# Retention and expert layer on eight cores: bulk loads placed inside SyncE's step list, two entry evictions exchanged, all orders planned anew

## The chip, the cores and the metric

The kernel runs on the 8 cores of one Trainium2 chip, as one program with other data on each core. The metric is the device time in microseconds of the slowest core; no core waits for another inside the program. The median of the runs before is 161.69 us (three runs: 160.11, 161.69 and 162.13).

## The reference

The input x has 2048 tokens of 128 channels. Everything is float32.

```python
xn = layernorm(x)
# retention branch, two layers i, 16 heads of 8 channels
p = layer_norm(h, ln1[i]) @ proj_w[i] + proj_b[i]        # q, k, v, xo
scores = (q @ k.T) * D                                   # D: causal decay per head
ret = (scores @ v) * silu(xo)
h = h + ret @ reto_w[i] + reto_b[i]
h = h + gelu(layer_norm(h, ln2[i]) @ ffn1_w[i] + ffn1_b[i]) @ ffn2_w[i] + ffn2_b[i]
# after two layers: layer_norm(h, lnf)
# expert branch on xn: softmax gate, the best 2 of 8 experts (256 wide), and a shared one (512 wide)
y = sum_e cw[:, e] * ((silu(xn @ w1[e].T + b1[e]) * (xn @ w3[e].T + b3[e])) @ w2[e].T + b2[e])
out = x + retention(xn) + y + shared(xn)
```

## The kernel before, in words

Every core computes 256 of the 2048 output tokens (its own), but layer 0 of the retention branch for all tokens that may precede them. The tokens lie in 4 blocks t of 512, processed in the order 0, 1, 3, 2; block 3 (`LAST`) holds the core's own tokens in its second half. Layer 1 and the expert branch run for the own tokens alone. Activations lie channels by tokens, `[128, 512]`.

The work is cut into steps with names such as `q.1.0` (the q projection of block 1 in layer 0), and each engine has a written list of steps (`PE`, `ACT_STEPS`, `DVE`, `POOL`, `SP`). An engine works its list strictly in order. A step of the same name on several engines is the same piece of work: TensorE makes a product into a PSUM bank (the digit behind the slash in `PE`), another engine evicts it, and the counts on which they wait are worked out from the lists. The steps that matter here:

- `warm.n`: a product of zeros (L986) into the retention bank, which nothing reads.
- `stats.t`, `var.t`, `norm.t`: mean and variance of a block's raw tokens on VectorE (L765 to L772), the reciprocal root on GpSimd (L518, two instructions a block), the normed rows on VectorE (L785). `spread.t.0`: TensorE turns the normed rows (L1025), ScalarE evicts them with gain and bias as `rows_n`.
- `base.t`, `centre.t`: ScalarE norms the block for the residual in place (L602), TensorE turns it (L1014), ScalarE evicts it to `xT`.
- `q`, `k`, `x`, `v` (L1034, L1042): the four projections. `turn_k`: k turned (L1068). `kv`: chunk states (L1090), summed up by a scan on VectorE.
- `score.t.l.g` (L1104), `pv` (L1125), `inter` (L1139), `gated`, `reto` (L1149): the retention. A score step needs `q_heads`, a copy of q with each head in rows of its own. SyncE makes it: in its step `q` it waits for ScalarE's eviction of q and issues four transfers inside the on-chip memory (L469, 64 KB each). Its step `v` issues two transfers (L478) that hand v to the other half of the rows.
- `turn_r`, `spread.t.2`, `ffn1` (L1157), `ffn2` (L1165): the second norm and the feed-forward part; ScalarE evicts `ffn1` with Gelu. `kvtok`, `kvs`: key and value sums of layer 1.
- `up.u.k` (L1193) and `down.u` (L1203): expert u, from the weights `unit_s`, a ring of 3; ScalarE evicts `up` with Silu (L679), VectorE multiplies. SyncE's step `down.u` waits for the product `down.u` and then loads expert u + 3.
- `centre_w`, `fold`, `fold_ffn`, `fold_rows`: weights and biases put in shape once a layer.

All bulk loads are on SyncE's queue. Before its first step SyncE issues, in this order: half of block 0, the first weights of layer 0, the blocks 1, 3 and 2, `decays`, the other weights of layer 0 (576 KB), expert 0, `small_2` (508 KB of constants), the first weights of layer 1, expert 1, the other weights of layer 1 (576 KB), expert 2. ScalarE's queue issues the other half of block 0, the constants `small_0` and `small_1`, the own tokens and `b2`.

Both in `stats` and in the steps of SyncE the wait comes ahead of the step's work and holds all that stands behind it:

```python
elif kind == "stats":
    t = step[1]
    dve.wait_ge(s_x[t], 16)
```

## Time and profile before

| | us |
|---|---|
| median of three runs | 161.69 |
| profiled execution, device time | 159.58 |
| its span on the slowest core (core 4) | 157.5 |
| spans of cores 1, 4 and 7 | 157.5, 157.5, 157.0 |
| spans of the other five | 154.5 to 155.4 |
| TensorE busy in the span | 148.0 |
| VectorE, ScalarE, GpSimd busy | 88.2, 82.4, 48.7 |

The device time of the profiled execution is 2.1 us above its longest span, and the median of the runs is 2.1 us above the device time. "PEclk" in the profile is the clock granted to TensorE as a share of 2.4 GHz: 1.00 is 2.4 GHz, 0.50 is 1.2 GHz.

### The profile page before, as it was taken

What the parts mean: (1) busy time and instruction counts of PE and PEld (TensorE: products, weight loads), DVE (VectorE), ACT (ScalarE), POOL (GpSimd) and SP (SyncE); (2) the same over time, 40 slices, a digit from 0 to 9 for tenths busy, and PEclk for the clock granted to TensorE, in tenths of its full rate; (3) what the DMA queues carried; (4) which work ended last, traced back from release to release, by engine and by line L of the source; (5) the groups of instructions that cost most, each with busy time, mean ns of one, the idle gap of its engine ahead of it and who ended that gap; (6) DMA issues with size and microseconds to landing.
All of it is one profiled execution on the core that took longest, in us unless ns stands there. A gap on an engine that the chain in (4) does not pass through costs nothing.

```text
span 157.5 us, 5661 instructions; the slowest of 8 cores (154.5 to 157.5 us)
## 1 busy us (share of the span) xinstructions
PE 148.0 (94%) x2340; PEld 103.4 (66%) x2340; DVE 88.2 (56%) x237; ACT 82.4 (52%) x189; POOL 48.7 (31%) x66
## 2 busy tenths in 40 slices
...
GB/s 111 188 291 317 305 242 66 58 28 58 35 40 4 17 54 4 67 4 4 4 6 0 6 99 5 100 0 4 2 0 37 27 11 100 104 93 29 179 0 33
DMA packets 5672, 10.77 MB, mean 68 GB/s; under 512 B 904, under 2 KB 2192, under 8 KB 5648
## 3 DMA queue, kind: packets, MB, share of 16 engines
...
q14 instruction: 6, 0.05, 0.1%
HBM read 7.93 MB, written 0.13 MB: 51 GB/s over the span
## 4 chain that ended last, share of the span: by engine, by line
PE 89%; DMA 6%; SPq 1%; DVE 1%; ACT 1%; issue 1%
PE banks L1193 11%; PE banks L1157 10%; PE banks L1165 10%; PE banks L1104 8%; PE banks L1034 7%; PE banks L986 6%; PE banks L1125 6%; DMA q_heads<-qT 6%; PE banks L1203 6%; PE banks L1051 5%; PE banks L1139 3%; PE banks L1211 3%; PE banks L1149 3%; PE banks L1025 2%; PE banks L1090 2%; PE banks L1001 1%
## 5 line engine op out<-in xcount | busy, mean ns | idle before, releaser
L870 DVE TENSOR_TENSOR scores<-banks,decays_s 128x512 f32<-128x512 f32 x27 | 17.0, 684 | 7.8 <-PE banks L1104 7.8
L1193 PE MATMUL banks<-xT,unit_s 128*128 128x256 f32 x80 | 19.8, 382 | 0.0
L545 POOL TENSOR_TENSOR scores<-scores,decays_s 128x512 f32<-128x512 f32 x9 | 11.5, 1274 | 24.7 <-ACT scores L577 24.7
L1165 PE MATMUL banks<-gelus,layer_s 128*128 128x512 f32 (+1 forms) x40 | 18.7, 556 | 0.0
L1157 PE MATMUL banks<-rows_n,layer_s 128*128 128x512 f32 (+1 forms) x40 | 17.5, 564 | 0.0
L577 ACT ACTIVATE gelus<-banks,biases 128x512 f32<-128x512 f32 (+1 forms) x20 | 12.3, 644 | 9.8 <-PE banks L1157 9.6
L679 ACT ACTIVATE silus<-banks,small 128x256 f32<-128x256 f32 x20 | 9.5, 473 | 14.2 <-PE banks L1193 13.0
L1104 PE MATMUL banks<-q_heads,kT 32*64 32x128 f32 x576 | 12.6, 310 | 4.4 <-DMA q_heads<-qT 4.4
L1193 PEld LDWEIGHTS banks<-xT,unit_s 128*128 128x128 f32 x80 | 14.6, 190 | 2.2 <-issue 0.5
L577 ACT ACTIVATE scores<-banks 128x512 f32<-128x512 f32 x9 | 5.4, 598 | 19.2 <-PE banks L1104 19.2
L1034 PE MATMUL banks<-rows_n,layer_s 128*128 128x512 f32 (+1 forms) x30 | 15.1, 604 | 0.0
L1104 PEld LDWEIGHTS banks<-q_heads,kT 32*64 32x64 f32 x576 | 10.1, 149 | 6.6 <-issue 6.1
L614 ACT ACTIVATE banks<-banks 128x128 f32<-128x128 f32 x34 | 9.0, 264 | 10.1 <-PE banks L1211 10.1
L526 POOL TENSOR_SCALAR var_eps<-square_sums 128x4 f32<-128x4 f32 (+1 forms) x10 | 1.9, 194 | 39.0 <-ACT banks L614 28.3
L935 DVE SCALAR_TENSOR_TENSOR hidden<-banks,small,silus 128x256 f32<-128x256 f32 x20 | 9.6, 479 | 5.9 <-ACT silus L679 5.8
L539 POOL TENSOR_TENSOR q_decayed<-qT,small 128x512 f32<-128x512 f32 (+1 forms) x5 | 5.8, 1160 | 18.4 <-PE banks L1139 15.8
L986 PE MATMUL banks<-zeros 128*128 128x512 f32 x16 | 10.0, 775 | 1.4 <-DVE zeros L965 1.4
L1203 PE MATMUL banks<-unit_s,hidden 128*128 128x128 f32 x80 | 10.8, 278 | 0.3 <-DVE hidden L935 0.3
L1125 PEld LDWEIGHTS banks<-scores,v_heads 128*32 128x32 f32 x576 | 8.5, 110 | 4.0 <-issue 4.0
L1203 PEld LDWEIGHTS banks<-unit_s,hidden 128*128 128x128 f32 x80 | 10.2, 192 | 1.3 <-issue 0.9
L557 POOL TENSOR_TENSOR k_group<-kv_tok,small 128x256 f32<-128x256 f32 x8 | 5.8, 726 | 15.9 <-DVE kv_tok L906 15.5
L1157 PEld LDWEIGHTS banks<-rows_n,layer_s 128*128 128x128 f32 x40 | 7.0, 190 | 5.1 <-issue 4.6
...
## 6 DMA issues: line engine op xcount, KB each, us to landing
unit_s<-in_units SPq DMA_DIRECT2D x10, 384.0 KB, 3.3
...
res<-in_x SPq DMA_DIRECT2D x3, 256.0 KB, 8.8
layer_s<-in_layer_w SPq DMA_DIRECT2D x2, 256.0 KB, 9.3
...
decays_s<-in_decays SPq DMA_DIRECT2D x1, 256.0 KB, 9.9
```

What stands on the lines that cost most here:

```text
L545: pool.tensor_tensor(mine, mine, over(decays_s[:, QUADS - 1], 2 * SIDES), ALU.mult).then_inc(masked.sem, 1)
L577: return act.activation(to, source, func, **more).then_inc(made.done[made.bank(step, j)], 1)
L870: taken(step, r, dve.tensor_tensor(scores[:, score_slot(step), r], p, over(decays_s[:, r], 2 * SIDES), ALU.mult))
L935: taken(step, 0, dve.scalar_tensor_tensor(out=hidden[:, u % 2, k, :], in0=bank(step)[:, OWN:2 * OWN], scalar=col("b3")[:, b:b + 1], in1=si ...
L986: done(pe.matmul(ret[:], zeros[:, 0:P], zeros[:], start=True, stop=True))
L1034: done(pe.matmul(to[:, c], weight(kind, l), normed(("spread", t, w))[:, c], start=True, stop=True))
L1104: ins = pe.matmul(to, kT[quad(r), n, at], q_heads[quad(r), n, half * PAIR:(half + 1) * PAIR, at], start=True, stop=True, skip_group_check= ...
L1125: ins = pe.matmul(ret[quad(r), tokens(2 * g + i, a)], v_heads[:, n, a, 2 * g + i, r, j * QP:(j + 1) * QP], scores[:, slot, r, i * SIDES + ...
L1157: done(pe.matmul(to[:, c], weight("ffn1", l, f), normed(("spread", t, w))[:, c], start=True, stop=True))
L1165: done(pe.matmul(to, weight("ffn2", l, f), gelus[:, n, f, c], start=(f == 0), stop=(f == FFN - 1)))
L1193: ins = pe.matmul(to[:, n * OWN:(n + 1) * OWN], unit_s[:, u % UP_RING, a:a + P], xnT, start=True, stop=True)
L1203: ins = pe.matmul(tile_of(to, i if u < UNITS - 1 else 0), tile_of(hidden[:, u % 2, k], i), unit_s[:, u % UP_RING, (4 + k) * P:(5 + k) * P] ...
```

## The change

1. The loads from block 2 on stand in SyncE's step list, and are issued when the list reaches them. Only block 0, the first weights, the blocks 1 and 3 and `decays` are issued ahead of it. `load.x.2` is the list's first step, now behind `decays`. The weights and constants come behind the steps `q.0.0` and `v.0.0`, some of them behind `q.1.0` and `v.1.0`, and the last weights of layer 1 behind `q.3.0` and `v.3.0`.
2. On ScalarE `spread.0.0` stands ahead of `base.0`, which now follows `spread.1.0`.
3. TensorE's list has 6 steps `warm` where it had 8: one instead of three between `spread.0.0` and `q.0.0`.
4. The lists of all engines have another order, with other banks. Every other step is still there once on each engine.

```diff
 PE = """
-    warm.0 warm.1 warm.2 warm.3 cbias/0 warm.4 spread.0.0/1 warm.5 warm.99 warm.6 q.0.0/2 k.0.0/3 centre.0/4 v.0.0/5
+    warm.0 warm.1 warm.2 warm.3 cbias/0 warm.98 spread.0.0/1 warm.99 q.0.0/2 v.0.0/3 k.0.0/4 x.0.0/5 turn_k.0.0/6
...
-    score.3.1.1/0651 kv.3.1/43 down.2/2 up.3.0/0 up.4.1/1 pv.3.1.1 down.3/6 inter.3.1 up.4.0/5 reto.3.1/3 up.5.0/4
+    turn_r.2.1/1 down.0/3 up.2.1/6 kvtok.2.1/0 kvtok.2.0/2 up.2.0/4 down.1/5 up.3.0/1 up.3.1/3 kvs.2.0/0 kvs.2.1/2 down.2/6
+    kv.3.1/45 down.3/1 up.4.1/0 inter.3.1 up.4.0/2 reto.3.1/3 up.5.0/6 turn_r.3.3/4 up.5.1/5 down.4/1 up.6.0/0 spread.3.3/3
...
 ACT_STEPS = """
-    fill.4 fill.5 base.0 spread.0.0 q.0.0 k.0.0 centre.0 spread.1.0 v.0.0 spread.3.0 x.0.0 q.1.0 score.0.0.0 q.3.0
+    fill.4 fill.5 spread.0.0 q.0.0 k.0.0 x.0.0 v.0.0 spread.1.0 base.0 score.0.0.0 q.1.0 k.1.0 spread.3.0 v.1.0 x.1.0 q.3.0
...
 SP = """
-    q.0.0 v.0.0 q.1.0 v.1.0 q.3.0 v.3.0 q.2.0 v.2.0 down.0 down.1 v.3.1 q.3.1 down.2 down.3 down.4 down.5 down.6
+    load.x.2 q.0.0 v.0.0 load.weights.0.1 load.unit.0 q.1.0 v.1.0 load.unit.1 load.unit.2 load.weights.1.0 load.small.2
+    q.3.0 v.3.0 load.weights.1.1 q.2.0 v.2.0 q.3.1 v.3.1 down.0 down.1 down.2 down.3 down.4 down.5 down.6
 """
...
             load_x(1)
             load_x(LAST)
-            load_x(2)
             sp.dma_start(decays_s[:], decays.rearrange("p (r n) -> p r n", r=QUADS)).then_inc(s_decays, 16)
-            load_weights(0, 1)
-            load_unit(0)
-            sp.dma_start(small_s[2][:], small_3).then_inc(s_small[2], 16)
-            load_weights(1, 0)
-            load_unit(1)
-            load_weights(1, 1)
-            load_unit(2)
             for step in ORDER_OF["sp"]:
+                if step[0] == "load":
+                    kind, n = step[1], step[2:]
+                    if kind == "x":
+                        load_x(*n)
+                    elif kind == "weights":
+                        load_weights(*n)
...
```

SyncE's instructions at the start of the program, before and in the change (`layer_s` are weights, 128x512 the first and 128x1152 the other ones of a layer; `res` are the blocks of x; `unit_s` is an expert):

```order
L434 DMA res<-in_x 128x512 x3
L448 DMA decays_s<-in_decays 128x512
L438 DMA layer_s<-in_layer_w 128x1152
L441 DMA unit_s<-in_units 128x768
L451 DMA small_2<-in_small_3 128x1016
L438 DMA layer_s<-in_layer_w 128x512
L441 DMA unit_s<-in_units 128x768
L438 DMA layer_s<-in_layer_w 128x1152
L441 DMA unit_s<-in_units 128x768
L469 DMA q_heads<-qT 32x512 x4
```

```order
L434 DMA res<-in_x 128x512 x2
L447 DMA decays_s<-in_decays 128x512
L434 DMA res<-in_x 128x512
L471 DMA q_heads<-qT 32x512 x4
L480 DMA v_turned<-v_tok 64x512 x2
L438 DMA layer_s<-in_layer_w 128x1152
L441 DMA unit_s<-in_units 128x768
L471 DMA q_heads<-qT 32x512 x4
L480 DMA v_turned<-v_tok 64x512 x2
L441 DMA unit_s<-in_units 128x768 x2
```

Seven loads moved from in front of the first `q_heads` transfers to behind them, and block 2 moved behind `decays`.

VectorE at the start, from `cbias` (the copy to `centred_b`) on, before and in the change. In both lists a group of BN_STATS, BN_AGGR and two TENSOR_SCALAR is one step `stats`; by the lists they are `stats.1`, `stats.3`, `stats.2` before, and `stats.2`, `stats.1`, `stats.3` in the change, of which the last group is shown:

```order
L765 BN_STATS stats<-res 128x6 x4
L768 BN_AGGR mean_var<-stats 128x2 x4
L771 TENSOR_SCALAR var_eps<-mean_var 128x4
L772 TENSOR_SCALAR var_eps<-mean_var 128x4
L785 TENSOR_SCALAR norm_tok<-res,mean_var,rstd 128x128 x8
L806 TENSOR_TENSOR v_tok<-banks,small 128x512
L827 TENSOR_TENSOR k_tok<-banks,small 128x512
L745 TENSOR_REDUCE row_sums<-layer_s 128x5
L746 SCALAR_TENSOR_TENSOR layer_s<-row_sums,layer_s 128x640
```

```order
L767 BN_STATS stats<-res 128x6 x4
L770 BN_AGGR mean_var<-stats 128x2 x4
L773 TENSOR_SCALAR var_eps<-mean_var 128x4
L774 TENSOR_SCALAR var_eps<-mean_var 128x4
L808 TENSOR_TENSOR v_tok<-banks,small 128x512
L778 SCALAR_TENSOR_TENSOR base_shift<-mean_var,rstd 128x4
L787 TENSOR_SCALAR norm_tok<-res,mean_var,rstd 128x128 x4
L829 TENSOR_TENSOR k_tok<-banks,small 128x512
L787 TENSOR_SCALAR norm_tok<-res,mean_var,rstd 128x128 x4
```

`norm.1` stood directly behind the three steps `stats`; now the eviction of `v.0.0` and a `shift` stand between, and `stats.2` leads the three.

ScalarE where the feed-forward steps of blocks 0 and 1 meet the first experts, before and in the change (gelus are `ffn1`, silus are `up`, and a line ACT_TABLE_LOAD is a load of ScalarE's function table):

```order
L577 ACT_TABLE_LOAD
L577 ACTIVATE gelus<-banks,biases 128x512
L679 ACT_TABLE_LOAD
L679 ACTIVATE silus<-banks,small 128x256 x4
L577 ACT_TABLE_LOAD
L577 ACTIVATE gelus<-banks,biases 128x512 x2
```

```order
L579 ACTIVATE gelus<-banks,biases 128x512 x2
L681 ACT_TABLE_LOAD
L681 ACTIVATE silus<-banks,small 128x256
L579 ACT_TABLE_LOAD
L579 ACTIVATE gelus<-banks,biases 128x512
L681 ACT_TABLE_LOAD
L681 ACTIVATE silus<-banks,small 128x256
L579 ACT_TABLE_LOAD
L579 ACTIVATE gelus<-banks,biases 128x512 x2
L616 ACTIVATE banks,square_sums<-banks 128x128 x4
L681 ACT_TABLE_LOAD
L681 ACTIVATE silus<-banks,small 128x256
```

Four Silu evictions stood together between two table loads; three of them now stand singly between Gelu evictions, with five loads.

## Rows read from the trace of the kernel before

**Rows 1.** The page: the chain of waits by engine.

```profile
PE 89%; DMA 6%; SPq 1%; DVE 1%; ACT 1%; issue 1%
```

**Rows 2.** The view of waits, TensorE: waiting line <- releaser, total us, times, longest.

```profile
PE banks L1104 <- DMA q_heads<-qT: 4.4, 1, 4.4
...
PE banks L1025 <- DVE norm_tok L785: 1.1, 1, 1.1
```

**Rows 3.** Chain of waits in order of time: start us, us, what.

```profile
9.41 2.58 PE banks L986 x6
...
26.64 2.00 PE banks L1034 x2
...
39.72 0.44 PE banks L1068 x4
40.16 0.86 PE banks L1034 x2
...
85.11 1.03 PE banks L1125 x64
...
98.07 0.89 PE banks L1203 x8
```

**Rows 4.** Timeline of TensorE: start us, us, instructions, xcount (two a matmul), idle before.

```profile
13.98 1.06 PE L1042 MATMUL banks<-layer_s,rows_n 128*128 128x128 f32 x8
```

**Rows 5.** View of DMA, issues of single stretches: KB each, us to landing (x1, x2, decays).

```profile
res<-in_x SPq DMA_DIRECT2D x1, 256.0 KB, 7.3
...
res<-in_x SPq DMA_DIRECT2D x1, 256.0 KB, 9.7
...
decays_s<-in_decays SPq DMA_DIRECT2D x1, 256.0 KB, 9.9
```

**Rows 6.** Timeline of SyncE's queue: start us, us of issuing, xcount.

```profile
1.63 1.38 SPq L434 DMA_DIRECT2D res<-in_x  x3
3.05 0.61 SPq L448 DMA_DIRECT2D decays_s<-in_decays  x1
...
13.66 2.46 SPq L469 DMA_DIRECT2D q_heads<-qT  x4
```

**Rows 7.** Timeline of VectorE.

```profile
10.96 0.87 DVE L765 BATCH_NORM_STATS2 stats<-res 128x6 f32<-128x128 f32 x4 [0.24 <-DMA res<-in_x]
...
12.42 0.86 DVE L765 BATCH_NORM_STATS2 stats<-res 128x6 f32<-128x128 f32 x4
...
13.92 2.12 DVE L785 TENSOR_SCALAR norm_tok<-res,mean_var,rstd 128x128 f32<-128x128 f32 x4
...
16.98 0.68 DVE L806 TENSOR_TENSOR v_tok<-banks,small 128x512 f32<-128x512 f32 x1
17.58 0.67 DVE L827 TENSOR_TENSOR k_tok<-banks,small 128x512 f32<-128x512 f32 x1
```

**Rows 8.** Timeline of GpSimd: q's decay product.

```profile
14.69 1.26 POOL L539 TENSOR_TENSOR q_decayed<-qT,small 128x512 f32<-128x512 f32 x1
```

**Rows 9.** Busy time by stretch, core 4, then core 0; PEclk behind the busy times.

```profile
25.00:30.00 5.00, 5.00 (x74) 3.53 (x59) 3.06 (x6) 1.70 (x3) 1.27 (x1) 0.50 0.05 17
30.00:35.00 5.00, 5.00 (x136) 3.96 (x136) 1.62 (x6) 2.35 (x6) 0.22 (x1) 0.62 0.26 56
...
25.00:30.00 5.00, 5.00 (x88) 3.30 (x80) 3.22 (x8) 3.13 (x6) 1.27 (x1) 0.75 0.20 43
```

**Rows 10.** Timeline of ScalarE: a table load between two evictions.

```profile
57.15 0.69 ACT L577 ACTIVATE gelus<-banks,biases 128x512 f32<-128x512 f32 x1
57.86 1.28 ACT L679 ACT_TABLE_LOAD   x1
59.15 2.15 ACT L679 ACTIVATE silus<-banks,small 128x256 f32<-128x256 f32 x4
```

**Rows 11.** The page's groups of instructions: the squares of `turn_r` on ScalarE.

```profile
L614 ACT ACTIVATE banks<-banks 128x128 f32<-128x128 f32 x34 | 9.0, 264 | 10.1 <-PE banks L1211 10.1
```

**Rows 12.** View of DMA, 85 to 158 us: loads of experts 3 to 9.

```profile
unit_s<-in_units SPq DMA_DIRECT2D x7, 384.0 KB, 3.1
```

More of the change, by code:

```diff
@@ L80 @@
-    up.0.1/6 kv.1.0/32 turn_k.2.0/4 v.2.0/1 ffn1.0.0.2/6 ffn1.0.0.3/4 ffn2.0.0.0/0 ffn1.0.0.1/1 inter.1.0 kv.2.0/56
-    ffn2.0.0.1 reto.1.0/2 pv.3.0.0 score.2.0.0/3415 turn_r.1.2/6 pv.3.0.1 x.2.0/2 ffn2.0.0.2 kv.3.0/35 spread.1.2/4
-    ffn2.0.0.3 centre.2/6 gate/1 inter.3.0 ffn1.1.0.0/2 ffn1.1.0.1/3 ffn1.1.0.3/5 ffn1.1.0.2/4 ffn2.1.0.0/6 reto.3.0/1
-    ffn2.1.0.1 pv.2.0.0 turn_r.3.2/0 ffn2.1.0.2 cw_turn/2 ffn2.1.0.3 acc/5 score.2.0.1/3410 spread.3.2/2 down.0/6
-    turn_r.0.1/5 fold.1/0 pv.2.0.1 ffn1.3.0.3/3 ffn1.3.0.0/4 inter.2.0 ffn1.3.0.2/1 down.1/2 reto.2.0/5 kvtok.0.1/6
@@ L90 @@
-    turn_r.3.3/0 up.5.1/2 down.4/1 up.6.0/6 spread.3.3/3 up.6.1/5 ffn1.3.1.0/0 ffn1.3.1.3/4 ffn1.3.1.1/2 ffn1.3.1.2/1
-    down.5/3 ffn2.3.1.0/6 up.7.1/5 ffn2.3.1.1 down.6/0 ffn2.3.1.2 up.7.0/1 ffn2.3.1.3 up.8.1/2 turn_r.3.4/3 up.8.0/4
-    down.7/0 up.9.0/5 up.9.1/6 down.8/1 down.9/2 last/4
+    warm.0 warm.1 warm.2 warm.3 cbias/0 warm.98 spread.0.0/1 warm.99 q.0.0/2 v.0.0/3 k.0.0/4 x.0.0/5 turn_k.0.0/6
+    spread.1.0/0 kv.0.0/12 score.0.0.0/4356 q.1.0/0 v.1.0/1 k.1.0/2 spread.3.0/6 x.1.0/0 turn_k.1.0/1 q.3.0/2 v.3.0/6
@@ new lines @@
+    kv.1.0/01 centre.0/2 fold_ffn.0/4 centre.1/3 pv.0.0.0 score.0.0.1/5201 k.3.0/6 centre.3/4 fold.1/3 spread.2.0/5
+    score.1.0.0/2043 turn_k.3.0/6 up.0.1/1 fold_rows.1/2 pv.0.0.1 q.2.0/3 inter.0.0 v.2.0/0 score.1.0.1/5462 k.2.0/1
+    pv.1.0.0 turn_k.2.0/3 reto.0.0/2 pv.1.0.1 kv.2.0/05 turn_r.0.2/1 x.3.0/4 inter.1.0 kv.3.0/63 spread.0.2/2 reto.1.0/0
+    x.2.0/5 score.3.0.0/1436 turn_r.1.2/0 ffn1.0.0.0/5 ffn1.0.0.3/2 ffn1.0.0.1/1 pv.3.0.0 ffn2.0.0.0/6 spread.1.2/4
+    ffn2.0.0.1 score.3.0.1/0351 ffn1.1.0.0/2 ffn1.1.0.2/4 up.0.0/0 ffn2.1.0.0/1 pv.3.0.1 ffn1.1.0.3/3 inter.3.0 up.1.0/2
@@ L104 @@
 DVE = """
-    stats.0 norm.0 cbias shift.0 stats.1 stats.3 stats.2 norm.1 norm.3 v.0.0 turn_k.0.0 centre_w.0 norm.2 v_turn.0.0
-    score.0.0.0 v.1.0 fold_ffn.0 fold_rows.1 shift.3 shift.2 score.0.0.1 shift.1 centre_w.1 v_turn.1.0 kv.0.0 turn_k.1.0
-    v.3.0 gated.0.0 score.1.0.0 reto.0.0 v_turn.3.0 score.1.0.1 turn_k.3.0 score.3.0.0 spread.0.2 score.3.0.1 up.0.0 up.0.1
-    turn_k.2.0 up.1.0 v.2.0 up.1.1 kv.1.0 v_turn.2.0 gated.1.0 kv.2.0 reto.1.0 score.2.0.0 kv.3.0 spread.1.2 gate ffn2.0.0.0
@@ L109 @@
-    gated.3.0 reto.3.0 choose ffn2.1.0.0 acc score.2.0.1 spread.3.2 down.0 fold.1 gated.2.0 down.1 reto.2.0 kvtok.0.1
-    kvtok.0.0 kvs.0.1 spread.2.2 kvs.0.0 ffn2.3.0.0 kvtok.1.0 ffn2.2.0.0 kvs.1.0 kvtok.1.1 kvtok.3.1 kvtok.3.0 spread.3.1
-    fold_ffn.1 kvs.1.1 kvs.3.0 v_turn.3.1 kvtok.2.1 kvtok.2.0 up.2.1 kvs.2.1 up.2.0 kvs.2.0 up.3.1 score.3.1.1 kv.3.1 up.3.0
-    down.2 up.4.1 down.3 gated.3.1 reto.3.1 up.4.0 up.5.0 up.5.1 down.4 spread.3.3 up.6.0 up.6.1 down.5 down.6 up.7.1
-    ffn2.3.1.0 up.7.0 up.8.1 up.8.0 down.7 turn_r.3.4 up.9.0 up.9.1 down.8 down.9 last
+    stats.0 norm.0 cbias stats.2 stats.1 stats.3 v.0.0 shift.0 norm.1 turn_k.0.0 norm.2 kv.0.0 norm.3 v_turn.0.0 v.1.0
```

48 lines of the change are left out of this document (30 added, 18 removed).

## The prediction

> **What bounds the kernel.** I read the page's chain first [rows 1]: TensorE holds 89% of the way to the end and transfers 6%. The waits of TensorE say where it stands still [rows 2]: 4.4 us for `q_heads` and 1.1 us for the normed rows of block 1; the only others are for the zeros in the first two us and 0.3 us at the last expert. From about 25 us to 153 us it has none. So from there on the time is the sum of its products, and a new order can't win anything but only lose; what can be won lies ahead of 25 us.
>
> The 4.4 us. SyncE issued the first `q_heads` from 13.66 us on, and the last of them was issued at 15.5 us [rows 6]; TensorE could start `score.0.0.0` only at 24.63 us, 9 us later, because that queue still had 3 MB of loads in front.
>
> The third term is the clock. After that wait the clock granted to TensorE is 0.50 (1.2 GHz) in 25 to 30 us and 0.62 in 30 to 35 on core 4 [rows 9]. A share of 0.62 in 5 us is 3.8 us at 0.5, so the core ran slow until 33.8 us, from 24.63 on 9.2 us of work, which at 2.4 GHz would have been 4.6: the loss is 4.6 us. The projection `q.3.0` shows it, 2.00 us against 0.86 for the same product later [rows 3]. Core 0 had 0.75 in 25 to 30 us [rows 9], slow until 27.5 us, and lost about 1.7; that is the 3 us by which the spans in the table differ. The slowest core counts.
>
> **The change, part by part.** Both kernels are alike until `spread.0.0` ends at 9.41 us, since nothing ahead of it moves but the eviction.
>
> Zero products. Before, three follow `spread.0.0`: 2.58 us [rows 3]. One is left, 0.86 us. ScalarE no longer does `base.0` first, so the rows of `spread.0.0` are out about 0.8 us after 9.41, under the zero product that is left. `q.0.0` then starts at 10.27 us instead of 11.99.
>
> The products until the next wait. In the change: q 0.87, v 1.06, k 0.86, x 0.86, `turn_k` 0.44 [rows 3, 4] make 4.1 us, so TensorE reaches `spread.1.0` at 14.4 us.
>
> `q_heads`. SyncE issues it at about 12 us (q evicted 1.7 us sooner), ends the four issues at 14.5 us, and only block 2 and `decays` are in front. The 4.4 us wait goes.
>
> What is late next: the normed rows of block 1. VectorE now opens with `stats.2`, and holds `stats.1`, whose block is there at 1.63 + 7.3 = 8.9 us [rows 5, 6], until block 2 lands. Before, block 2 (the third of the three issues, at 2.55) landed at 12.3 us and `decays` behind it at 12.95 [rows 5, 6]. In the change block 2 is behind `decays`. Bounds: 12.95 us if the last of the two still lands there; 10.9 us, where the load ahead of them landed (the wait that ends at 10.96, [rows 7]), if with nothing behind them both come at once. I take 12.2 us, near the upper end, since the queue in the rows delivers in its order.
>
> From that landing: three `stats` of 1.48 us (start to start, [rows 7]) are 4.45; `v.0.0` 0.60 (start to start) and the shift 0.08; then `norm.1`. That takes 2.12 us in the rows and not 1.1, since one of its four instructions was held while GpSimd multiplied q [rows 7, 8]. In the change GpSimd has two `var` steps ahead of that product and starts it some 5.5 us after the landing, again inside `norm.1`, so I keep 2.12 (1.1 is the other bound). Together 7.25 us: `spread.1.0` starts at 12.2 + 7.25 = 19.45 us, a wait of 5.05 us.
>
> First sum: time of TensorE between 9.41 us and the end of the last early wait that isn't its own products. Before 2.58 + 1.1 + 4.4 = 8.1 us. After 0.86 + 5.05 = 5.9. Gain 2.2 us; at the bounds of the landing 1.4 and 3.5 us, and 1 more without the held instruction.
>
> About that landing: the Trainium skill ("DMA: Bandwidth & Descriptors", Latency and other measured facts) says that a lighter load on HBM makes a transfer's fixed cost smaller. By this rule block 2 would come near the lower bound, and the first sum would be 3.5. No row before shows block 2 without loads behind it.
>
> After that wait. `kv.0.0` waits some 0.2 us for `turn_k` evicted (0.60 [rows 7]); `score.0.0.0` follows at about 20.5 us, its `q_heads` there since about 17. I followed the lists by hand up to `score.0.0.1`: VectorE has `score.0.0.0` masked about 1.5 us ahead of `pv.0.0.0`. The other weights of layer 0 are issued behind `v.0.0`, at about 18.5 us. 576 KB, half as much again as an expert that lands in 3.1 us [rows 12], are there at about 23, and `centre_w.0` comes at 25. `small_2` and the three loads ahead of it are 1.5 MB, issued from about 26 us on (behind v of block 1); at the rate of the start, 3 MB in the 11 us from 12.95 to about 24, they are there at about 32, four us ahead of `fold_rows.1`'s eviction. I cost the moved loads at nothing; if the cover of 2 us were gone, each us late there would be one us of VectorE and a part of it of TensorE.
>
> The clock. A wait of 5 us is as long as the one after which all cores fell, so it falls again; the lower bound of the cost is 0, if the wait is under 4 us and the clock holds. What follows is other work: before, two projections, then turns and one-column products (`spread.2.0`, `fold_ffn.0`, `fold_rows.1`) ran while core 4 was still slow; now q, v, k, x of block 1 and q, v of block 3 follow. Core 0 came back during a projection. Upper bound 4.6 us as before, near one 1.7. Since the worst of eight cores counts I take 3.0, between them. Gain 1.6 us.
>
> Later parts. Three more table loads on ScalarE, 1.28 each [rows 10]. The dense place: from `ffn1.1.0.2` made to `up.1.1` out, five loads (6.4), three Silu (0.5 each), four Gelu (0.69 each) [rows 10], four squares (1.1) [rows 11] and VectorE's 0.5 are 12.2 us. TensorE has 13 products of 0.86 there, a `pv` of 1.03, an `inter` of about as much, and a `turn_r` and a `spread` of at least 0.44 [rows 3], 14.2 us, before it needs that bank. Hidden, with 2.0 us to spare (1.3 at `ffn2.1.0.1`). Experts: `down.0` now stands 4.3 us of products ahead of `up.3.0` (four at 0.86 and a `down` at 0.89 [rows 3]), and lets SyncE load expert 3, which takes 3.1 [rows 12]. Hidden with about a us; so are experts 4 and 5. The rest changes places at 0, with at most 1.5 us for small waits in the range.
>
> Sum: 2.2 + 1.6 = 3.8 us. The profiled execution's 159.58 becomes 155.8. The median of the runs is 2.1 above it, so I forecast 157.9 for the median.
>
> **Rivals.**
>
> A, the early wait is short: block 2 lands by 11 us, TensorE waits under 4 us, and the clock holds on most cores. For it: `stats.3` found its block at 10.96 us with all loads behind it. Against: a wait of 3.8 us is left. Gain 3.4 + 2.6 to 4.6: 6 to 8 us off the median, 153.7 to 155.7.
>
> B, no net change: block 2 at 12.95 us and the clock as slow as long as before on one of eight cores. Gain 1.4 or less: 160.3 to 161.7. For it: three of eight cores had the long slow stretch.
>
> C, slower: ScalarE's five table loads. If each held ScalarE for twice the 1.28 us, its stretch would be 12.2 + 6.4 = 18.6 us against 14.2, TensorE would wait 4.4 us in mid kernel, and the clock would fall again, up to 4.6 more. With 3.8 gained that is up to 5.2 slower: 166.9. Waits begin at 0.4 us more a load; the sign turns where wait and clock together pass 3.8 us. Against: between the Gelu and the Silu there are 1.3 us in all [rows 10]. The Trainium skill ("ScalarE: Activation LUTs", What ACT_TABLE_LOAD costs) gives 1.28 us for the load, as here, and a drain of 1.38 us with every switch, 2.66 in all; by that C is what would happen. The trace has no such drain between those rows.
>
> D, the change doesn't do what it says: `q_heads` still waits in the queue, behind block 2. By 14.5 us that load has landed at either bound; 0.02.
>
> **Chances.** Forecast (gain 1.4 to 6): 0.60. A 0.12. B with D 0.15. C, and other new waits of its kind, 0.13. Two per cent is 3.2 us, about what a measurement can tell; the forecast's own cases lie above that in about two of three. Faster by over 2%: 0.39 + 0.12 = 0.51. Within: 0.21 + 0.15 = 0.36. Slower by over 2%: 0.13. Range 153.8 (A) to 161.6 (B with no gain).
>
> **What would show it.** In the waits of TensorE the row for `q_heads` gone, and one for `norm_tok` at `spread.1.0` of 3.7 to 5.8 us from about 14.4 us on. VectorE standing before `stats.2` until 11 to 13 us, for a transfer. `q.0.0` at 10.3 us. `norm.1` of 2.1 us. PEclk at 0.5 for 3 to 7 us from 18 on. ScalarE with 15 table loads and no wait of TensorE for it. I am wrong if TensorE waits over 0.5 us anywhere behind 25 us, or if block 2 lands outside the bounds.

## The result, and the profile after

The changed kernel took **163.57 us** in the median of 5 runs (162.38 to 164.01), the kernel before 161.41 beside it (159.9 to 162.13): a ratio of 1.019, 95% interval 1.014 to 1.024. It is slower beyond the noise; whether by as much as 2% the interval leaves open. Every ratio here compares only executions in the faster of two states that an execution can be in, while the medians are of all of them. I had forecast 157.9, in a range of 153.8 to 161.6. The profiled execution took 163.11 us, with a span of 161.3 on its slowest core, core 1; before that span was 157.5.

The waits of TensorE after, core 1 (columns as in [rows 2]):

```profile
PE banks L1027 <- DVE norm_tok L787: 4.6, 1, 4.6
PE banks L1127 <- issue: 2.6, 2, 2.2
...
PE banks L1141 <- issue: 0.5, 1, 0.5
PE banks L1205 <- DVE hidden L937: 0.3, 1, 0.3
PE banks L1106 <- issue: 0.2, 1, 0.2
```

The row for `q_heads` of [rows 2] is gone and the one for `norm_tok` has come, as forecast. Three rows of another kind are new: waits at L1127 (scores by values), L1141 (product with the carried state) and L1106 (scores) whose releaser is `issue`, which means that the engine waited for nothing that the profile shows. The one at L1106 is a short wait of 0.17 us at 21.40 us, in the early part; the other two rows are the subject of what follows. The timelines of TensorE and VectorE give the places (start us, us, instructions, in brackets the idle time before):

```profile
19.32 1.09 PE L1027 MATMUL banks<-small,norm_tok 128*128 128x128 f32 x4 [4.64 <-DVE norm_tok L787]
...
33.08 0.98 PE L1127 MATMUL banks<-scores,v_heads 128*32 128x64 f32 x55
36.27 0.48 PE L1127 MATMUL banks<-scores,v_heads 128*32 128x64 f32 x9 [2.21 <-issue]
36.68 2.01 PE L1106 MATMUL banks<-q_heads,kT 32*64 32x128 f32 x64
```

```profile
12.02 0.87 DVE L767 BATCH_NORM_STATS2 stats<-res 128x6 f32<-128x128 f32 x4 [3.80 <-DMA res<-in_x]
...
17.09 2.08 DVE L787 TENSOR_SCALAR norm_tok<-res,mean_var,rstd 128x128 f32<-128x128 f32 x4
```

The reader is to see two things. First, the early part is what I had worked out: on this core block 2 is there at 12.02 us (12.2 forecast; 10.92 to 11.82 us on the other seven), `norm.1` is 2.08 us long (2.12), and TensorE waits 4.64 us (5.05), against [rows 7]. Second, at 34 us TensorE stops *inside* a step: 55 of the 64 short matmuls of `pv.0.0.0`, then 2.21 us of nothing, then the other 9. All operands of that step were there: in the kernel every wait of a `pv` step stands ahead of its first matmul. On all eight cores the gap stands behind the same 55 matmuls; it is 0.2 to 2.2 us long.

Busy time by stretch, core 1 (granted clock third from the right, then the share of the DMA engines and GB/s; compare [rows 9]):

```profile
15.00:20.00 5.00, 0.68 (x4) 0.71 (x4) 4.93 (x20) 1.79 (x4) 5.00 (x6) 0.82 0.28 67
20.00:25.00 5.00, 4.83 (x132) 3.24 (x132) 3.67 (x13) 2.92 (x6) 1.66 (x2) 0.50 0.64 200
25.00:30.00 5.00, 5.00 (x28) 3.30 (x27) 3.73 (x7) 3.55 (x7) 1.72 (x2) 0.99 0.20 66
30.00:35.00 5.00, 4.06 (x141) 3.57 (x140) 4.15 (x12) 5.00 (x13) 0.00 (x0) 1.00 0.79 217
35.00:40.00 5.00, 3.73 (x75) 2.58 (x75) 1.20 (x2) 1.08 (x3) 1.11 (x2) 0.53 0.40 149
40.00:45.00 5.00, 4.94 (x85) 4.05 (x84) 1.60 (x5) 2.82 (x6) 1.42 (x3) 0.79 0.62 158
```

Before, the clock granted to TensorE fell once, to 1.2 GHz. Here it falls twice on core 1: behind the wait for `norm_tok`, which it does on all eight cores, and again at the gap, which it does on cores 1, 2 and 4, whose gaps are 2.2, 1.4 and 1.1 us. In the stretch of the gap the DMA engines are 0.79 busy. SyncE's queue says with what, and the list of loads in 24 to 45 us when they landed (KB each, us from issue to landing):

```profile
26.11 2.35 SPq L471 DMA_DIRECT2D q_heads<-qT  x4
28.51 1.20 SPq L480 DMA_DIRECT2D v_turned<-v_tok  x2
29.75 1.06 SPq L441 DMA_DIRECT2D unit_s<-in_units  x2
30.86 0.43 SPq L438 DMA_DIRECT2D layer_s<-in_layer_w  x1
31.33 0.69 SPq L458 DMA_DIRECT2D small<-in_small  x1
```

```profile
unit_s<-in_units SPq DMA_DIRECT2D x2, 384.0 KB, 6.4
...
small<-in_small SPq DMA_DIRECT2D x1, 508.0 KB, 7.4
```

These are the moved loads, 1.5 MB, on their way from 30 to 39 us, over the gap. A unit that loads alone takes 3.1 us [rows 12], here 6.4.

**The sum on core 1**, against 157.5 us. Zero products and early waits: 8.1 us before, 0.87 + 4.64 + 0.17 = 5.7 now, a gain of 2.4. First clock fall: slow from 19.3 to about 25.1 us, 5.8 us that hold 2.9 us of work, so a loss of 2.9 instead of 4.6, a gain of 1.7. Together 4.1, where I had 3.8. Against that: the waits of the kind `issue` behind the early part, 2.6 + 0.5 = 3.1 (the 0.2 at L1106 is the 0.17 already counted; 0.34 of the 2.6 and the 0.5 come late, at 56 and 60 us); the second clock fall, slow from 36.27 to about 42.1 us, a loss of 2.9; and the clock once more, late in the kernel. The chain of waits in order of time (start, us, what) shows the last:

```profile
144.15 1.76 PE banks L1159 x8
...
147.28 1.05 PE banks L1195 x4
...
150.45 1.05 PE banks L1195 x4
...
153.15 0.86 PE banks L1195 x4
```

The same product takes 1.05 us at 147 and 150 us and 0.86 at 153; the granted clock was 0.81 on all eight cores for a time that began between 143 and 148 us. From 146.81 to 152.93 us the eight rows of the chain are 6.14 us where they would be 5.19 at the full clock: 1.0 us. In all 4.1 - 3.1 - 2.9 - 1.0 = -2.9, against the measured -3.8; 0.9 us are not accounted for.

### The profile page after: what moved, and what is told of

It reads as the page before. It is cut to its first block, busy times and chain, and to the rows that moved or that the text cites. A ratio compares the mean times of both kernels' runs of the same rounds, so it can differ in the third digit from the quotient of the medians.

```text
span 161.3 us, 5657 instructions; the slowest of 8 cores (154.6 to 161.3 us)
## 1 busy us (share of the span) xinstructions
PE 148.2 (92%) x2336; PEld 102.9 (64%) x2336; DVE 88.1 (55%) x237; ACT 85.9 (53%) x192; POOL 48.9 (30%) x66
## 4 chain that ended last, share of the span: by engine, by line
PE 84%; DMA 6%; DVE 5%; issue 3%; SPq 1%; ACT 0%; DVEq 0%
PE banks L1195 11%; PE banks L1167 10%; PE banks L1159 10%; PE banks L1106 7%; PE banks L1036 7%; PE banks L1127 6%; DMA res<-in_x 6%; PE banks L1205 5%; PE banks L1053 5%; PE banks L1141 3%; PE banks L1213 3%; PE banks L1027 3%; PE banks L1151 2%; PE banks L1092 2%; PE banks L1044 2%
## 5 line engine op out<-in xcount | busy, mean ns | idle before, releaser
L1195 PE MATMUL banks<-xT,unit_s 128*128 128x256 f32 x80 | 20.9, 388 | 0.0
L547 POOL TENSOR_TENSOR scores<-scores,decays_s 128x512 f32<-128x512 f32 x9 | 11.4, 1271 | 27.1 <-ACT scores L579 27.1
L681 ACT ACTIVATE silus<-banks,small 128x256 f32<-128x256 f32 x20 | 9.5, 476 | 15.6 <-PE banks L1195 13.6
L1159 PE MATMUL banks<-rows_n,layer_s 128*128 128x512 f32 (+1 forms) x40 | 17.3, 558 | 0.0
L1036 PE MATMUL banks<-rows_n,layer_s 128*128 128x512 f32 (+1 forms) x30 | 15.9, 631 | 0.1
L1127 PEld LDWEIGHTS banks<-scores,v_heads 128*32 128x32 f32 x576 | 8.7, 110 | 8.1 <-issue 8.1
L1127 PE MATMUL banks<-scores,v_heads 128*32 128x64 f32 x576 | 10.6, 222 | 2.6 <-issue 2.6
L1106 PE MATMUL banks<-q_heads,kT 32*64 32x128 f32 x576 | 12.5, 310 | 0.2 <-issue 0.2
L1106 PEld LDWEIGHTS banks<-q_heads,kT 32*64 32x64 f32 x576 | 10.0, 148 | 4.0 <-issue 3.9
L530 POOL TENSOR_TENSOR rstd<-var_eps,minus_half 128x4 f32<-128x4 f32 (+1 forms) x10 | 9.5, 946 | 0.8
```

The lines of the kernel that those rows point to most:

```text
L530: pool.tensor_tensor(rstd[:, t, w, 0, i], var_eps[:, t, w, 0, i], minus_half[:, 0, i], ALU.pow).then_inc(rstd_ready.sem, 1)
L547: pool.tensor_tensor(mine, mine, over(decays_s[:, QUADS - 1], 2 * SIDES), ALU.mult).then_inc(masked.sem, 1)
L1036: done(pe.matmul(to[:, c], weight(kind, l), normed(("spread", t, w))[:, c], start=True, stop=True))
L1106: ins = pe.matmul(to, kT[quad(r), n, at], q_heads[quad(r), n, half * PAIR:(half + 1) * PAIR, at], start=True, stop=True, skip_group_check= ...
L1127: ins = pe.matmul(ret[quad(r), tokens(2 * g + i, a)], v_heads[:, n, a, 2 * g + i, r, j * QP:(j + 1) * QP], scores[:, slot, r, i * SIDES + ...
L1159: done(pe.matmul(to[:, c], weight("ffn1", l, f), normed(("spread", t, w))[:, c], start=True, stop=True))
```

## The experiments

**The theories.** *Theory 1*: TensorE ran out of instructions. The DMA view lists packets of a kind of their own beside the data, here for 33.5 to 34 us on core 1 (queue, kind, packets, MB, share), and the page has 19 of them in the whole execution:

```profile
q1 hardware_dynamic: 70, 0.18, 110.4%
q8 instruction: 1, 0.02, 11.3%
```

```profile
q8 instruction: 19, 0.31, 0.8%
```

So instructions come in blocks of 16 KB over the same 16 DMA engines whose time the view shares out to the data. The Trainium skill ("Runtime: NRT & Kernel Launch", Instruction fetch mechanics) says that an engine's instructions stream in blocks of 16 KiB, 256 instructions, fetched by a DMA queue of its own sequencer, and that the cost at a block's edge is "mostly hidden". The trace agrees on the size: 19 packets of `q8` are 0.31 MB, and 19 times 256 is 4864, for 4672 recorded instructions of TensorE. On the cost at the edge it does not agree: there are stops of up to 2.2 us in the change, 3.6 us in E5 and 4.4 us in E4. Theory 1 says that the edge is hidden only while the DMA engines are free or the products long: a step such as `pv` uses 128 instructions (64 matmuls, 64 weight loads) in 1 us, a projection of two 512-column products 4. *Theory 2*: the new orders cost the time. *Theory 3*: the gap is a detail, and the early wait with its clock fall costs the time.

Core 0 of the changed kernel, TensorE's timeline with the first two of its four gaps, speaks for theory 1:

```profile
33.14 0.33 PE L1127 MATMUL banks<-scores,v_heads 128*32 128x64 f32 x9 [0.19 <-issue]
33.51 1.20 PE L1106 MATMUL banks<-q_heads,kT 32*64 32x128 f32 x64
34.64 1.12 PE L1036 MATMUL banks<-rows_n,layer_s 128*128 128x512 f32 x2
35.60 0.60 PE L1016 MATMUL banks<-small,res 128*128 128x128 f32 x4
36.04 0.73 PE L996 MATMUL banks<-small,layer_s 128*128 128x1 f32 x6
36.63 0.64 PE L1027 MATMUL banks<-small,norm_tok 128*128 128x128 f32 x4
37.32 0.83 PE L1106 MATMUL banks<-q_heads,kT 32*64 32x128 f32 x34
38.97 0.69 PE L1106 MATMUL banks<-q_heads,kT 32*64 32x128 f32 x30 [0.81 <-issue]
```

Counting the matmuls between the first gap and the second (9 + 64 + 2 + 4 + 6 + 4 + 34 = 123) and as many weight loads makes 246 recorded instructions; from there to the third gap, in `inter.0.0`, it is 249 in the same count. Waits for semaphores are not recorded, so a fixed 256 fits both. The other cores fit too: every gap over 0.3 us on the eight cores stands behind recorded matmul 335, 458, 583, 833 or 958, counted from the start, which are steps of 123, 125, twice 125 and 125.

The packets say more. The trace has the start and length of each. On core 1 the second one of `q8` in the span started at 33.97 us and had landed at 34.88; TensorE had come to the edge at 34.06 and went on at 36.27, 1.4 us behind the landing. On all eight cores TensorE goes on 1.3 to 1.6 us behind the landing of that packet. So the gap is a wait for it.

### E1: all bulk loads first, as before; the new orders kept

```diff
+            load_x(2)
             sp.dma_start(decays_s[:], decays.rearrange("p (r n) -> p r n", r=QUADS)).then_inc(s_decays, 16)
+            load_weights(0, 1)
+            load_unit(0)
+            sp.dma_start(small_s[2][:], small_3).then_inc(s_small[2], 16)
+            load_weights(1, 0)
+            load_unit(1)
+            load_weights(1, 1)
+            load_unit(2)
...
-    load.x.2 q.0.0 v.0.0 load.weights.0.1 load.unit.0 q.1.0 v.1.0 load.unit.1 load.unit.2 load.weights.1.0 load.small.2
-    q.3.0 v.3.0 load.weights.1.1 q.2.0 v.2.0 q.3.1 v.3.1
+    q.0.0 v.0.0 q.1.0 v.1.0 q.3.0 v.3.0 q.2.0 v.2.0 q.3.1 v.3.1
```

Expected:

> The changed kernel's orders, with all bulk loads issued first and in the order of the kernel before. Theory T1: TensorE stands still inside pv.0.0.0 (0.2 to 2.2 us, on every core after the same 55 of its 64 recorded products, released by nothing that the trace shows) because its next block of instructions is brought by a transfer that has to pass the four loads in flight from 30 to 37 us. With the loads done by 24 us this gap is under 0.2 us on all cores and there is no fall of the clock at 33 to 36 us. The wait for q_heads comes back: score.0.0.0 at 23.5 to 24.7 us instead of 20.5 to 21.4. Time: 3 us more of early wait, 2 to 5 us less on the slowest core: 160 to 163 us. Rival T2: the new orders are short of something at pv.0.0.0 whatever the loads do; the gap stays at 0.2 to 2.2 us, and with the wait for q_heads on top the time is 166 us.

Measured: 160.77 us, ratio to the kernel before 1.010 (1.006 to 1.015). The gap in `pv.0.0.0` is gone on every core; a wait of 0.3 to 0.6 us at the product with the carried state (`inter.1.0`) is left on seven. `norm_tok` costs 4.1 to 5.9 us and `q_heads` 1.9 to 4.0, and the clock is at 1.2 GHz for 10.2 to 13.7 us (6.8 in the change). So the new orders are 1% slower with the old loads, by waits that have names. They don't make the gap in `pv.0.0.0`; the small one in `inter.1.0`, which no core of the kernel before has, comes with them.

### E2: four loads ahead of `q.1.0` in SyncE's list

```diff
-    load.x.2 q.0.0 v.0.0 load.weights.0.1 load.unit.0 q.1.0 v.1.0 load.unit.1 load.unit.2 load.weights.1.0 load.small.2
+    load.x.2 q.0.0 v.0.0 load.weights.0.1 load.unit.0 load.small.2 load.weights.1.0 load.unit.1 load.unit.2 q.1.0 v.1.0
```

Expected:

> The changed kernel with one edit of SyncE's list: the four loads (experts 1 and 2, the first weights of layer 1, small_2) stand before q.1.0 instead of behind v.1.0, so that they run from about 19 to 27 us. T1: the gap in pv.0.0.0 goes (under 0.3 us on all cores), GpSimd no longer waits 11 us for small_2, the clock does not fall a second time on the slowest core; 3 us of wait and 3 us of clock there are won, 1 to 2 us on the others: 159 to 161 us. T2: the gap stays, 163 us.

Measured: 157.66 us, 0.989 (0.985 to 0.993), where the change has 1.019. Nothing but four loads was moved, by about 10 us; the orders are those of the change. The clock falls a second time on no core. The gap in `pv.0.0.0` is 0 on two cores, about 0.5 on four, 1.1 and 1.8 on the others: smaller, but not under 0.3 us everywhere, as I had expected. The mean over the cores falls only from 1.0 to 0.6 us, so the shorter gap by itself is a small part of the 3%. The larger part goes with the clock: no second fall, no late stretch at 0.81, and the first fall lasts 3.4 us on four cores and 6.8 on four, where it was 6.8 on all; what shortened it was not tried. The run refutes theory 2 for the time, since the same orders are faster than the kernel before. It leaves theory 3 little: the early wait (4.0 to 5.8 us) and a clock fall behind it are still there.

### E3: four zero products in the early wait

```diff
-    spread.1.0/0 kv.0.0/12
+    warm.90 warm.91 warm.92 warm.93 spread.1.0/0 kv.0.0/12
```

Expected:

> The changed kernel with four more products of zeros between turn_k.0.0 and spread.1.0, 3.4 us of the wait of 3.6 to 4.6 us. If the fall of the clock after the early wait is what costs (theory T3), the granted clock stays at 1.00 until the gap in pv.0.0.0, the steps up to it run 2 to 3 us sooner, and the time falls by 2 to 3 us to about 161. If VectorE's own chain sets the pace there (it still has norm.2, kv, norm.3, v_turn to do), TensorE only waits later, and the time stays at 163 us.

Measured: 162.74 us, 1.022 (1.018 to 1.026). They did what they were to do, as core 0 shows in the stretches 15 to 20, 20 to 25 and 35 to 40 us, and it was worth nothing:

```profile
15.00:20.00 5.00, 3.22 (x10) 1.23 (x9) 4.90 (x23) 1.71 (x4) 5.00 (x6) 1.00 0.28 65
20.00:25.00 5.00, 4.85 (x144) 3.54 (x143) 4.89 (x13) 3.48 (x7) 3.00 (x4) 1.00 0.77 202
35.00:40.00 5.00, 3.35 (x82) 2.41 (x82) 0.84 (x2) 0.73 (x2) 1.18 (x2) 0.70 0.24 94
```

```profile
32.27 0.87 PE L1127 MATMUL banks<-scores,v_heads 128*32 128x64 f32 x47
36.66 0.44 PE L1127 MATMUL banks<-scores,v_heads 128*32 128x64 f32 x17 [3.51 <-issue]
```

The clock stays at 1.00, the waits for `norm_tok` are 0.4 to 2.0 us, and the gap grows to 1.9 to 3.5 us. TensorE gets to the edge of its block 0.7 to 1.8 us sooner on seven cores (32.0 to 33.2 us, where it was 32.8 to 34.1), waits there for its packet, and on the mean of the cores goes on no sooner: at 33.9 to 36.7 us, where it was 33.0 to 36.3. Here the clock falls on every core only at the gap, from 33 to 37 us on. Theory 3 falls. The rows hold more than that. The four zero products are 8 recorded matmuls and 8 weight loads, 16 instructions, and the gap has moved by 8 matmuls with their 8 weight loads, from 55 to 47. It is tied to the number of an instruction, not to a step: in both kernels it stands behind 335 recorded matmuls.

### E4: block 2's statistics last

```diff
-    stats.0 norm.0 cbias stats.2 stats.1 stats.3 v.0.0
+    stats.0 norm.0 cbias stats.1 stats.3 stats.2 v.0.0
...
-    var.0 tables var.2 var.1 q.0.0 var.3
+    var.0 tables var.1 var.3 q.0.0 var.2
```

Expected:

> The changed kernel with the three steps stats, and GpSimd's var, in the order of the kernel before: block 1, block 3, block 2. The step of my prediction: VectorE waits from 8 to 12 us for block 2 while block 1 is there at 8.9 us. norm.1 then starts 2.4 us sooner (14.7 instead of 17.1), TensorE's wait at spread.1.0 shrinks from 3.6 to 4.6 us to 1.2 to 2.2, the clock does not fall, and the time falls by 2.4 us and by up to 3 us of clock: 158.5 to 161 us, with the gap in pv.0.0.0 still there. Rival: what stands behind (v.0.0, kv.0.0, or q_heads) takes up the wait; then 163 us.

Measured: 159.77 us, the kernel before 159.21 beside it. One run took 156.7 us and three 159.2 to 160.7, too far apart for a ratio, so this run shows nothing on the time. In its trace the early wait falls to 1.1 to 2.4 us, and the gap is 0.7 to 4.4 us. It goes the way of E3: part of what is won ahead of the gap is lost in it.

### E5: the loads as an addition to the kernel before

This one isolates the mechanism. The kernel before keeps its orders and its early loads, and the four loads are issued a second time at about 30 us, into a tile that nobody reads.

```diff
-    q.0.0 v.0.0 q.1.0 v.1.0 q.3.0 v.3.0
+    q.0.0 v.0.0 q.1.0 v.1.0 decoy q.3.0 v.3.0
...
+            def spare_loads():
+                sp.dma_start(spare_s[:, 0:6 * P], units[1]).then_inc(s_spare, 16)
+                sp.dma_start(spare_s[:, 6 * P:12 * P], units[2]).then_inc(s_spare, 16)
+                sp.dma_start(spare_s[:, 12 * P:12 * P + FIRST_W], layer_w[1, :, 0:FIRST_W]).then_inc(s_spare, 16)
+                sp.dma_start(spare_s[:, 12 * P + FIRST_W:12 * P + FIRST_W + small_3.shape[-1]], small_3).then_inc(s_spare, 16)
```

Expected:

> The kernel before, its orders and its early loads untouched, with four more loads that nobody uses: the two units, the block of layer-1 weights and the third block of constants are loaded a second time, into a spare tile, behind the turned values of block 1 in SyncE's queue, where the changed kernel has these same four loads (issued at about 30 to 32 us). It computes all that the kernel before computes. Theory 1, the late instructions: TensorE's instructions come over the same DMA engines, and dense steps of short products run dry when a large load runs. Expected: in the 31 to 40 us stretch, where the kernel before has no wait of the kind issue over 0.2 us, a wait of 0.5 to 4 us appears inside one of the steps of 64 short products (scores, scores by values, keys by values), on most cores after the same number of its matmuls; the time rises by 1 to 3%. The copies of q heads of block 3, issued behind the loads, land later too (over 3 us instead of 2.3), and if TensorE's wait is for q_heads and there is none of the kind issue, it is that. Theory 2, the new orders of the steps are what lost the time: no issue wait over 0.3 us, time within 0.5% of before. Theory 3, the clock alone: no gap, granted clock falls nowhere behind 30 us, same time.

Measured: 163.62 us, 1.027 (1.020 to 1.034). TensorE on core 6, which in the kernel before ran the same step whole:

```profile
36.84 1.09 PE L1136 MATMUL banks<-scores,v_heads 128*32 128x64 f32 x62
40.18 0.30 PE L1136 MATMUL banks<-scores,v_heads 128*32 128x64 f32 x2 [2.25 <-issue]
```

```profile
33.51 1.25 PE L1125 MATMUL banks<-scores,v_heads 128*32 128x64 f32 x64
```

The first fence is the kernel with the spare loads, the second the kernel before. Seven of eight cores have the gap, 2.2 to 3.6 us long, on each behind 62 of 64 matmuls. The waits for `q_heads` (4.2 to 5.1 us) are as in the kernel before, so it isn't those copies that were late. The next copies, those for block 3, do land later (4.2 us on core 6, where they took 2.6), but TensorE doesn't wait for them. No step was moved here, and the new wait is of the same kind, in the same sort of step.

The second packet of `q8` in the span closes the account (us; "edge" is where TensorE needs it, all eight cores except in the last row):

| | packet landed | TensorE at the edge | went on | behind the landing |
|---|---|---|---|---|
| kernel before | 32.4 to 35.9 | no stop | 34.1 to 37.7 | 1.3 to 2.3 |
| the change | 31.7 to 34.9 | 32.8 to 34.1 | 33.0 to 36.3 | 1.3 to 1.6 |
| E3 | 32.5 to 35.4 | 32.0 to 33.2 | 33.9 to 36.7 | 1.0 to 1.6 |
| E5, seven cores | 36.1 to 38.7 | 34.8 to 37.9 | 37.7 to 40.2 | 1.3 to 1.6 |

In the kernel before this packet starts 4.9 to 7.8 us behind the end of the one before it, with the spare loads 8.1 to 11.2. Each takes only about 1 to 2 us: it starts late, it isn't slow. The clock falls a second time on the seven cores with the gap, within 1.2 us of its end, and not on the eighth.

### E6 to E9: a kernel that is faster than both

E6 is E2 and E4 together. E7 is E2 with units 1 and 2 not ahead of `q.1.0`, but behind `v.2.0` in SyncE's list; E8 is E7 and E4 together.

```diff
-    load.unit.0 load.small.2 load.weights.1.0 load.unit.1 load.unit.2 q.1.0 v.1.0
-    q.3.0 v.3.0 load.weights.1.1 q.2.0 v.2.0 q.3.1 v.3.1
+    load.unit.0 load.small.2 load.weights.1.0 q.1.0 v.1.0
+    q.3.0 v.3.0 load.weights.1.1 q.2.0 v.2.0 load.unit.1 load.unit.2 q.3.1 v.3.1
```

Expected:

> The changed kernel with two edits together: the four bulk loads ahead of q heads of block 1 (as in e2), and block 2's sums, eviction and rstd behind those of blocks 1 and 3 (as in e4). Theory 1 (late instructions cost the gap, the wait for norm_tok costs only itself and a clock fall): both gains add: norm_tok wait 1 to 2.5 us instead of 4 to 5.8, granted clock over 0.7 through 15 to 30 us on most cores; but TensorE comes to its dense steps 2 to 3 us sooner, nearer to the loads, so that the gap in the first product of scores by values is 0.5 to 2.5 us. Sum about 1 us under e2: ratio 0.975 to 0.99 to the kernel before. Rival: the instruction block lands at a fixed time set by the loads, so what is won ahead of it is lost in the gap (as with e3): time as e2, ratio 0.985 to 0.993, gap 2 to 4 us.

> The changed kernel with the second part of layer 0's weights, unit 0, the third block of constants and the first part of layer 1's weights ahead of q heads of block 1, and units 1 and 2 (0.8 MB, needed by TensorE at about 57 and 85 us) not in the stretch from 18 to 37 us at all, but behind the turned values of block 2 (at about 50 us). Theory 1: with less than two thirds of the bytes in the DMA engines ahead of 33 us, the gap in the first product of scores by values is under 0.3 us on every core (e2: 0 to 1.8), and none opens at 50 to 56 us over 0.5 us; time 0.3 to 1 us under e2, ratio 0.980 to 0.988. Rival: the gap has nothing to do with the number of bytes in flight: gaps as in e2, time as e2.

> e7 and e4's order of the statistics together. Theory 1: gap under 0.5 us although TensorE comes to the dense steps 2 to 3 us sooner than in e7, norm_tok wait 1 to 2.5 us, clock over 0.7 through 15 to 30 us on most cores: 1 to 3 us under e7, ratio 0.965 to 0.98. Rival (fixed time of the instruction block): the gap grows to 1 to 3 us and the time is that of e7, within 0.5 us.

Measured: E6 158.26 us, 0.987 (0.981 to 0.993); E7 158.96, 0.994 (0.990 to 0.999); E8 156.38, 0.981 (0.974 to 0.988). E6, at 0.987 to E2's 0.989, doesn't show that the two gains add: its early wait is 1.3 to 2.4 us a time and its gap at most 1.6, and its time can't be told from E2's. That is the time its rival gave, though not the rival's gap of 2 to 4 us. E7 missed its range of 0.980 to 0.988, and E8, at 0.981, just missed its 0.965 to 0.98. The gap in `pv.0.0.0` shrank to 0.5 us or less in E7 and 0.2 in E8, as theory 1 has it. But I had expected no new gap over 0.5 us at 50 to 56 us, and was wrong: the one in `inter.1.0`, 0.4 to 0.8 us in E2, grew to up to 2.3 in E7 and up to 2.6 in E8. This is core 1 of E8, first SyncE's queue, then TensorE:

```profile
47.76 1.07 SPq L441 DMA_DIRECT2D unit_s<-in_units  x2
```

```profile
50.25 1.08 PE L1141 MATMUL banks<-q_decayed,state 32*32 32x64 f32 x52
53.90 0.46 PE L1141 MATMUL banks<-q_decayed,state 32*32 32x64 f32 x12 [2.57 <-issue]
```

The gap had followed the loads: I had put them beside the next dense stretch. E9 therefore has SyncE wait for a product that stands ahead of long ones, and E8 ran once more beside it.

```diff
                     elif kind == "unit":
+                        if n[0] > 0:
+                            wait_made(sp, {1: ("ffn2", 0, 0, 0), 2: ("up", 1, 1)}[n[0]])
                         load_unit(*n)
```

Expected:

> The kernel of e8 once more, beside e9 on the same chip: 0.974 to 0.988 of the kernel before. All theories: a gap of the kind issue of 0.6 to 2.6 us inside inter.1.0 (the product with the carried state in block 1, at 50 to 54 us), while the two units issued at about 48 us are on their way.

> e8, with unit 1 issued only when the product ffn2.0.0.0 is made (at about 64 us) and unit 2 when up.1.1 is made (at about 77 us), each one 0.4 MB load beside long products of 512 columns. Theory 1: the gap inside inter.1.0 falls from 0.6 to 2.6 us to under 0.3 us on every core, and no other gap over 0.3 us opens at 64 to 85 us; unit 1 lands in about 3 us, before up.1.0 at about 73 us. Time 0.5 to 2 us under e8b on the same chip, ratio to before 0.965 to 0.98. Rival: the gap in inter.1.0 is made by something else in its place (the order of steps, or the four-part copies of q heads of block 2): it stays over 0.5 us, time as e8b.

Measured: E8 again 156.48 us, 0.983 (0.977 to 0.989), its gap 0.2 to 1.7 us. E9 **154.13 us, 0.966 (0.961 to 0.971)**: 3.4% faster than the kernel before. Its units land in 3.2 us, and up to 110 us none of the eight cores has a wait of the kind `issue` over 0.2 us behind 54 us. The gap in `inter.1.0` did not fall under 0.3 us, as I had said it would: it is 0.3 to 0.9 us on all cores, behind the same 52 of 64 matmuls, about what the same orders have with all loads first (0.3 to 0.6 in E1). Two cores also have 0.4 and 0.6 us in `pv.0.0.0`. What is on its way ahead of `inter.1.0` now are the copies of the q heads and values of block 2; whether they delay the packet was not tried. Nor does E9 differ from the kernel before by the gap alone: its early wait is 1.4 to 2.7 us, and on four cores the clock doesn't fall ahead of 150 us.

### E10: the same spare loads beside long products

```diff
-    q.1.0 v.1.0 decoy q.3.0 v.3.0 q.2.0 v.2.0 down.0 down.1 v.3.1
+    q.1.0 v.1.0 q.3.0 v.3.0 q.2.0 v.2.0 down.0 down.1 decoy v.3.1
...
             def spare_loads():
+                wait_made(sp, ("ffn2", 3, 0, 0))
```

Expected:

> The kernel before with the same four spare loads as in e5 (1.5 MB, into the same spare tile), but issued when the product ffn2.3.0.0 is made (at about 105 us), where TensorE has some 15 us of long products of 512 columns. It computes all that the kernel before computes. Theory 1 (a load costs time only where TensorE's steps of short products would use up a block of instructions faster than the next one arrives): no wait of the kind issue over 0.3 us behind 100 us on any core, time within 0.5% of before, though e5, with the same bytes at 30 us, takes 2.7% more. Rival (the bytes themselves cost time wherever they are moved, through SyncE's queue or through memory): 1 to 3% slower here too.

Measured: 159.53 us, 1.005 (1.001 to 1.009), and no wait of the kind `issue` over 0.2 us on any core. The same bytes in the same queue cost 2.7% at 30 us and 0.5% at 101 us. The rows of core 0 (the last load, then what TensorE does meanwhile) show the difference: 8 matmuls in 3.70 us, where `pv` has 64 in 1. Here too a packet of instructions comes late: the one that travels beside the loads starts 13.6 to 16.0 us behind the end of the one before it, where it is 11.4 to 12.5 us in the kernel before. TensorE gets there later still, and nobody waits.

```profile
102.20 0.43 SPq L450 DMA_DIRECT2D spare_s<-in_small  x1
```

```profile
103.63 3.70 PE L1169 MATMUL banks<-rows_n,layer_s 128*128 128x512 f32 x8
```

### E11: the change once more

Expected:

> The changed kernel itself once more, on the same chip as e10, for two things. The ratio to the kernel before there: 1.014 to 1.025 as measured first, if the loss is made by the gap and the clock falls at 20 to 40 us. And the granted clock late in the kernel: the first profile has 0.81 on most cores in 144 to 155 us, none of the runs e1 to e9 has. If that fall belongs to the changed kernel, it is here too; if it was of that one execution or its chip, it is not, and the gap of 0.2 to 2.2 us in the first product of scores by values is there alone.

Measured: 161.43 us, 1.013 (1.005 to 1.022), gaps in `pv.0.0.0` of 1.0 to 2.4 us on seven cores, and up to 2.3 us in `inter.0.0`. The granted clock is 1.00 from 138 to 155 us on all cores. So the change doesn't need the late fall, 1.0 us of the first profile, to be slower. Whether that fall belongs to the one execution or to all five of the first measurement is open: the cores' mean clocks were 0.928 to 0.983 there and are 0.947 to 0.989 here.

## Why the prediction was wrong, point by point

- **Zero products: right.** `q.0.0` started at 10.39 us on core 1 (10.27 forecast).
- **`q_heads`: right.** Its row is gone.
- **The wait for `norm_tok`: right.** 3.6 to 4.6 us on the eight cores of the first profile, 5.05 forecast and bounded by 3.7 and 5.8. Block 2 was there at 12.02 us on core 1 and at 10.92 to 11.82 on the other seven, between the bounds. The rule of the Trainium skill that I set against my 12.2 ("DMA: Bandwidth & Descriptors", Latency and other measured facts), a smaller fixed cost where the memory is loaded less, points to the lower bound, 10.9, and six of the eight cores lie nearer to that than to 12.2. No run separates that cost from the rest of the landing.
- **First clock fall: right in kind, the size partly luck.** It came, and its loss is 2.9 us. The 3.0 forecast was a value chosen between bounds of 0 and 4.6, and the same orders have slow stretches of 3.4 us on some cores in E2 and on one in E11.
- **Moved loads at nothing: the step that failed.** I asked whether their data would be late for VectorE, and named a cover of four us in one sentence and of two in the next. Two things were wrong in it. I took them to be issued from 26 us on and landed at 32; they were issued behind the four copies of q heads and the two of values, at 29.75 us, and the last landed at 38.8. That alone harmed little: GpSimd stood 11.4 us for the constants, and TensorE has no wait for it. And I did not ask what else the DMA engines carry. TensorE's own instructions do come over them, and no engine's list shows it. The price on core 1 was the gap of 2.2 us and the clock fall of 2.9, 5.1 us in a term that I had at 0.
- **"From about 25 us on there is no wait, so nothing can be won there but only lost": right as a sentence, wrong in its use.** [Rows 2] have no such wait because no bulk load ran beside the dense steps. That was a property of the old place of the loads: put some there, as E5 does, and seven cores stop.
- **Table loads, experts: right.** 15 table loads instead of 12, and no wait of TensorE for ScalarE behind the early part. Rival C did not come.
- **The rivals.** B and C had the sign (no gain, slower), neither the mechanism: it was a transfer-side cost in the middle of the kernel, and the 0.13 for "C, and other new waits of its kind" was all I had for it. My test "I am wrong if TensorE waits over 0.5 us anywhere behind 25 us" was the right test, and it came out against me.

Shown by the runs: the loads make the gap (E5 adds it to the kernel before; E1 takes it from the change, and E2 makes it smaller), it is tied to an instruction's number (E3), it ends 1.0 to 1.6 us behind the landing of one packet of instructions, which starts about 3 us late beside the loads (E5), a gap in another step grows when the loads are put beside that (E8), and beside long products the late packet stops nobody (E10). Not shown: why the packet starts late, whether it is asked for late or stands behind the data, since the records give no time of the request. The second clock fall goes with the gap in E5, on seven cores of seven and not on the eighth, and in E3, where the early fall is gone; in the first profile and E11 gaps of about 1 us come with and without it.
